# Six gate products of an image moved from VectorE to GpSimd in a triple-gate kernel

**Profiler page.** The page is one execution under the profiler, slowest core; times in us unless marked ns, Lnnn a source line. Parts: engine busy times, 40 slices in busy tenths (PEclk is TensorE's granted clock), DMA queues, the critical chain, the costliest instruction groups (busy, mean ns, idle before and its releaser), DMA issues.

```text
span 2855.0 us, 56345 instructions
## 1 busy us (share of the span) xinstructions
PE 1881.4 (66%) x18900; PEld 1248.1 (44%) x18900; DVE 2672.2 (94%) x2447; ACT 1977.8 (69%) x2303; POOL 2224.0 (78%) x1273
## 2 busy tenths in 40 slices
PE   4665466456544567677777777777777767777674
PEld 4664466456444334344343443343434434343341
DVE  7999999999998699999999999999999999999997
ACT  5777677767766367767777677767677677776774
POOL 8999999999997366767767777777776776767777
PEclk8887788778776667766667667776676666766675
DMA  9999889979980058888888888888888888888885
GB/s 335 410 354 323 298 300 324 317 281 320 323 298 12 7 199 300 297 296 285 300 302 294 290 292 296 299 296 285 289 299 301 289 287 302 295 293 288 292 288 209
DMA packets 250054, 811.13 MB, mean 284 GB/s; under 512 B 47866, under 2 KB 53284, under 8 KB 249892
## 3 DMA queue, kind: packets, MB, share of 16 engines
q1 hardware_dynamic: 220504, 797.70, 80.2%
q10 hardware_dynamic: 29388, 10.92, 1.4%
HBM read 532.19 MB, written 276.34 MB: 283 GB/s over the span
## 4 chain that ended last, share of the span: by engine, by line
POOL 54%; issue 28%; DVE 11%; PE 3%; ACT 1%; POOLq 1%; ACTq 0%; DMA 0%; DVEq 0%; SPq 0%
POOL image L443 30%; POOL scaled L402 16%; POOL fold L406 3%; DVE scaled L766 3%; DVE cmax_b L749 2%; POOL ws_parts L432 2%; DVE wmax L744 2%; DVE gates_ps L667 1%; POOL gate_ws L436 1%; PE conv_ps L872 1%; DVE wmax L679 1%; POOL pix L384 1%; DVE normed L684 1%; DVE gates_ps L663 1%; PE csum_ps L863 1%
## 5 line engine op out<-in xcount | busy, mean ns | idle before, releaser
L443 POOL TENSOR_TENSOR image<-image,scaled 128x1024 f32<-128x1024 f32 x499 | 1175.9, 2362 | 487.6 <-DVE scaled L766 486.3
L588 ACT ACTIVATE scaled<-image,small 128x1024 f32<-128x1024 f32 x502 | 620.5, 1236 | 365.5 <-POOL image L443 365.5
L521 ACT ACTIVATE normed<-image,small 128x1024 f32<-128x1024 f32 x512 | 629.9, 1231 | 174.3 <-issue 92.8
L744 DVE TENSOR_REDUCE wmax<-normed 128x8 f32<-128x1024 f32 x512 | 614.2, 1200 | 121.6 <-ACT normed L521 121.4
L491 ACT ACTIVATE normed<-image,small 128x1024 f32<-128x1024 f32 x512 | 589.2, 1151 | 76.4 <-issue 15.6
L749 DVE TRANSPOSE_TENSOR_REDUCE cmax_b<-normed 128x32 f32<-128x1024 f32 x512 | 631.4, 1233 | 0.0
L402 POOL TENSOR_TENSOR scaled<-image 128x1024 f32<-128x1024 f32 x256 | 603.9, 2370 | 33.1 <-DVE wmax L679 30.2
L766 DVE TENSOR_TENSOR scaled<-gates_ps,scaled 128x1024 f32<-128x1024 f32 x502 | 596.0, 1188 | 11.6 <-ACT scaled L588 10.1
L863 PE MATMUL csum_ps<-normed,mean_strip 128*32 128x128 f32 x8192 | 445.2, 352 | 237.0 <-ACT normed L521 199.8
L667 DVE SCALAR_TENSOR_TENSOR gates_ps<-image,small,gates_ps 128x1024 f32<-128x1024 f32 x480 | 592.1, 1277 | 0.0
L973 PE MATMUL gates_ps<-pix,gw_stack 54*128 54x512 bf16 (+2 forms) x1024 | 428.2, 504 | 190.1 <-DVE scaled L766 180.0
(11 more groups left out here) (98 smaller groups left out, 1332.1 us busy)
## 6 DMA issues: line engine op xcount, KB each, us to landing
image<-in_x SPq DMA_DIRECT2D x256, 1024.0 KB, 7.3
out<-image SPq DMA_DIRECT2D x512, 512.0 KB, 3.8
image<-in_x SPq DMA_DIRECT2D x480, 512.0 KB, 5.0
kept_pools<-pools ACTq DMA_DIRECT2D x16, 384.0 KB, 2.4
pools<-kept_pools SPq DMA_DIRECT2D x16, 384.0 KB, 4.7
pix<-via_s ACTq DMA_DIRECT2D x240, 12.0 KB
bands<-via_lines SPq DMA_DIRECT2D x1, 2688.0 KB, 12.8
via_s<-ws_parts ACTq DMA_DIRECT2D x64, 24.0 KB, 2.4
```

Of the source, the lines that this page charges most:

```text
L443: pool.tensor_tensor(image[:, r, f, :], image[:, r, f, :], scaled_unit(s, last), ALU.add).then_inc(added, 1)
L521: act.activation(normed[:, f, :], image[:, k, f, :], ACT.Identity, scale=col(A, f), bias=col(D, f)).then_inc(normed_ready, 1)
L588: act.activation(scaled_unit(s, last), image[:, r, f, :], ACT.Identity, scale=col(A3, f), bias=col(D3, f)).then_inc(scaled_ready, 1)
L744: dve.tensor_reduce(wmax[:, f, k * ROWS:(k + 1) * ROWS], normed[:, f, :].rearrange("p (r w) -> p r w", w=W), AX.X, ALU.max)
```

**Timings so far.**

| what | value |
|---|---|
| time, median of 3 runs | 2855.53 us (2855.34 to 2859.2) |
| the profiled execution's own time | 2856.72 us |
| span of its profile | 2855.0 us |
| mean granted TensorE clock | 0.715 of full speed |
| VectorE (DVE) busy | 2672.2 us, 94% |
| GpSimd (POOL) busy | 2224.0 us, 78% |
| ScalarE (ACT) busy | 1977.8 us, 69% |
| TensorE (PE) busy | 1881.4 us, 66% |
| DMA | 811.13 MB, mean 284 GB/s |
| adds of x on GpSimd (L443) | 499, 2362 ns each |
| products on VectorE (L766) | 502, 1188 ns each |
| scales on ScalarE (L588) | 502, 1236 ns each |

**Reference program.**

```python
def _zpool(z):
    return jnp.stack([z.max(axis=1), z.mean(axis=1)], axis=1)
def _gate(z, w, b):
    return sigmoid(_conv7(_zpool(z), w, b))
...
x_norm = (x - mean) * rsqrt(var + EPS) * bn_w + bn_b
x1 = transpose(x_norm, (0, 2, 1, 3))
o1 = transpose(_gate(x1, wH, bH) * x1, (0, 2, 1, 3))
x2 = transpose(x_norm, (0, 3, 2, 1))
o2 = transpose(_gate(x2, wW, bW) * x2, (0, 3, 2, 1))
o3 = _gate(x_norm, wS, bS) * x_norm
return x + gamma * (o1 + o2 + o3) / 3.0
```

**Change tried.** In every image but the last, the product of units 1, 4, 15, 18, 21 and 24 is GpSimd's. ScalarE first copies the unit's gate sum from PSUM to `gates_sb` (which takes the place of `fold2`, used in the first sweep alone); GpSimd multiplies it in place with the scaled unit and then adds it to x. There is one such buffer, so the copy waits for the add of the moved unit before. The scale of unit s + 2 waits for GpSimd's product of unit s, not for its add, and the gate sum of unit s + 2 for the copy. The counts of the remaining products are adapted.

```diff
--- before.py
+++ after.py
@@ -77,6 +77,7 @@
     H_CONV = {14 + n: range(2 * n, 2 * n + 2) for n in range(TAPS)}
     H_SIGMOID = max(H_CONV) + 1
     FILL = UNITS - LEAD
+    ON_POOL = (1, 4, 15, 18, 21, 24)
     assert max(SIGMOID) < UNITS - 3 and min(POOLS) > min(S_MEAN) and min(EARLY) > max(SIGMOID) - UNITS
 
 
@@ -110,6 +111,7 @@
 
         gate_ws = sb("gate_ws", [P, (C + W) // 2])
         ws_parts = sb("ws_parts", [P, PARTS, (C + W) // 2], BF16)
+        gates_sb = fold2[:, :, :].rearrange("p b x -> p (b x)")
         pools = sb("pools", [P, 3, C])
         wmax = sb("wmax", [P, HALVES, H])
         cmax_b = sb("cmax_b", [P, HALVES, WBLOCKS, QROWS, COLS])
@@ -205,6 +207,8 @@
         gates_ready = sem("gates_ready")
         scaled_ready = sem("scaled_ready")
         gated = sem("gated")
+        gates_out = sem("gates_out")
+        pool_gated = sem("pool_gated")
         added = sem("added")
         dve_added = sem("dve_added")
 
@@ -235,6 +239,18 @@
         def dve_adds(s):
 
             return sum(d < s for d in DVE_ADDS)
+
+        def on_pool(s, last):
+
+            return s in ON_POOL and not last
+
+        def pool_units(j, s, last=False):
+
+            return j * len(ON_POOL) + (0 if last else sum(p < s for p in ON_POOL))
+
+        def dve_units(j, s, last=False):
+
+            return j * (UNITS - len(ON_POOL)) + s - (0 if last else sum(p < s for p in ON_POOL))
 
         def gate_image(j, part):
 
@@ -439,8 +455,15 @@
 
             def add_x(j, s, last=False):
                 r, f = divmod(s, 2)
-                pool.wait_ge(gated, unit(j, r, f) + 1)
-                pool.tensor_tensor(image[:, r, f, :], image[:, r, f, :], scaled_unit(s, last), ALU.add
+                if on_pool(s, last):
+                    pool.wait_ge(gates_out, pool_units(j, s) + 1)
+                    pool.wait_ge(scaled_ready, unit(j, r, f) + 1)
+                    pool.tensor_tensor(gates_sb, gates_sb, scaled[:, f, :], ALU.mult).then_inc(pool_gated, 1)
+                    pool.wait_ge(pool_gated, pool_units(j, s) + 1)
+                else:
+                    pool.wait_ge(gated, dve_units(j, s, last) + 1)
+                product = gates_sb if on_pool(s, last) else scaled_unit(s, last)
+                pool.tensor_tensor(image[:, r, f, :], image[:, r, f, :], product, ALU.add
                                    ).then_inc(added, 1)
 
             def steps(j, last=False):
@@ -583,10 +606,21 @@
                     act.wait_ge(c_summed, unit(N, 0, 0))
                 elif last and before in DVE_ADDS:
                     act.wait_ge(dve_added, dve_adds(before) + 1)
+                elif not (first and before < 0) and on_pool(before % UNITS, last and before >= 0):
+                    act.wait_ge(pool_gated, pool_units(j, before) + 1 if before >= 0 else pool_units(j - 1, before + UNITS) + 1)
                 elif not first or before >= 0:
                     act.wait_ge(added, unit(j, 0, before) + 1 - (dve_adds(before) if last else 0))
                 act.activation(scaled_unit(s, last), image[:, r, f, :], ACT.Identity,
                                scale=col(A3, f), bias=col(D3, f)).then_inc(scaled_ready, 1)
+
+            def gates_to_sbuf(j, s, first=False):
+
+                r, f = divmod(s, 2)
+                act.wait_ge(gates_ready, unit(j, r, f) + 1)
+                if not (first and s == ON_POOL[0]):
+                    i = ON_POOL.index(s)
+                    act.wait_ge(added, unit(j, 0, ON_POOL[i - 1]) + 1 if i else unit(j - 1, 0, ON_POOL[-1]) + 1)
+                act.activation(gates_sb, gates_ps[:, f, :], ACT.Identity).then_inc(gates_out, 1)
 
             def sigmoid_h(m, first=False):
                 act.wait_ge(h_conv, m + 1)
@@ -614,6 +648,8 @@
                     if goes(TURNED, s, fill, last):
                         csum_leaves(gate_image(j, TURNED[s]), TURNED[s], fill)
                     if not fill:
+                        if on_pool(s, last):
+                            gates_to_sbuf(j, s, first)
                         scale(j, s // HALVES, s % HALVES, first, last)
                     if goes(TURNED, s, fill, last):
                         take_pools(gate_image(j, TURNED[s]), TURNED[s], fill)
@@ -774,7 +810,7 @@
                         wmax_unit(m, k, f, fill)
                         if not turned:
                             cmax_unit(m, k, f)
-                    if not fill:
+                    if not fill and not on_pool(s, last):
                         gate_unit(j, s // HALVES, s % HALVES, last)
                     if turned:
                         take_s_max(gate_image(j, TURNED[s]), TURNED[s], fill)
@@ -782,7 +818,7 @@
                             cmax_unit(m, k, f)
                     if last and s in DVE_ADDS:
                         r, f = divmod(s, HALVES)
-                        dve.wait_ge(gated, unit(j, r, f) + 1)
+                        dve.wait_ge(gated, dve_units(j, s, last) + 1)
                         dve.tensor_tensor(image[:, r, f, :], image[:, r, f, :], scaled_unit(s, last), ALU.add
                                           ).then_inc(dve_added, 1)
 
@@ -955,7 +991,7 @@
                 for f in range(HALVES):
                     ends[f].then_inc(picked, 1)
 
-            def spread(j, r, f, first=False):
+            def spread(j, r, f, first=False, last=False):
 
                 g = r // GTILES
                 if r == 0 and f == 0:
@@ -965,7 +1001,11 @@
                 if r % GTILES == 0 and f == 0:
                     pe.wait_ge(s_rows[g % 2], 2 * 16 * (j * (GROUPS // 2) + g // 2 + 1))
                 if not (first and r == 0):
-                    pe.wait_ge(gated, unit(j, r, f) - 1)
+                    i, before = (j, 2 * r + f - 2) if r else (j - 1, UNITS + f - 2)
+                    if on_pool(before, last and r):
+                        pe.wait_ge(gates_out, pool_units(i, before) + 1)
+                    else:
+                        pe.wait_ge(gated, dve_units(i, before, last and r) + 1)
                 rows = KROWS if r == 0 else KSAME if r % GTILES else KBOTH
                 for q in range(QUADS):
                     px = (r % GTILES) * TPX + q * QPX
@@ -989,7 +1029,7 @@
                         csum_unit(m, k, f, fill)
 
                     if s + 1 < UNITS and not fill:
-                        spread(j, (s + 1) // 2, (s + 1) % 2, first)
+                        spread(j, (s + 1) // 2, (s + 1) % 2, first, last)
                     if s + 1 == UNITS and not last:
                         spread(j + 1, 0, 0, fill)
                     if s in EARLY and not (last and EARLY[s][0] == UP):
```

**Forecast.** VectorE was taken to set the pace, GpSimd to bound units 15 to 24; 4 x 0.65 + 2 x 0.8 = 4.2 us an image, 63 us over 15, less about 8, gave 2800 us (range 2765 to 2838).

**Effect.** Change in run time: +0.22%.

With the change the kernel took 2865.4 us (median of 17 runs, 2860.62 to 2871.64), and the kernel before, run beside it, 2859.07 us. The ratio is 1.0022, 95% interval [1.0014, 1.003]: about 6 us slower. The forecast was 2800 us. The profiled execution has a span of 2862.9 us at a granted clock of 0.715, as before.

What follows compares the result with a forecast made beforehand.

Steps and rivals of the forecast that it cites:

- VectorE sets the pace, at 3.39 us a unit, and a product left out frees 1.11 us: Second sweep: VectorE takes a new unit every 3.39 us; 90 products taken away at 1.11 us each would be 100 us.
- GpSimd's product costs as much as its add: Moved units: each product added to GpSimd is priced like its add, two of which back to back took 4.70 us.
- Units 1 and 4 stand before idle stretches of GpSimd ... 0.8 us each: Units 1 and 4: GpSimd has room, but a scale held up by the late add delays the normalise; saving 0.8 us each.
- 0.65 us for each of these four: Units 15, 18, 21, 24: GpSimd becomes the bound, about 9.5 us per three units against 10.17, leaving 0.65 us each.
- 8 us for backlog running into GpSimd's other work: Steps with GpSimd's normalise and split: backlog from the moved products runs into them, about 8 us taken off the saving.
- The rival way to slower: Every moved unit: GpSimd stands still for a ScalarE pass, three units take 10.7 us, +48 us; slower by over 0.2%: 0.11.

**Why the prediction was wrong.**

The prediction was that moving six gate products an image from VectorE to GpSimd brings 2800 us, 55 us less than before. The change made the kernel about 6 us slower (ratio 1.0022).

**The main cause is one copy's place in ScalarE's order.** ScalarE's copy of unit 1's gate sum, which the change adds, waits for TensorE in each of the 15 images, for 4.07 to 6.39 us: for units 0 and 1 the sum has an extra part (the H gate, 2.2 us more of TensorE for each) and comes late. The scale and the normalise behind it, which need no gate sum, wait with it, and VectorE then waits for the normalised unit, 3.35 us in the traced image. That copy alone, put into the kernel before with nothing moved, cost 33.3 us (2889.0 against 2855.7 us), 2.2 us an image. Taking unit 1 out of the change gave 2828.02 us, 28 us faster than before. Leaving it in but issuing its copy one step later gave 2833.75 us. The Trainium skill, "PSUM — Partial Sum Buffer", section "Engine vs sequencer instructions", says that the queues of ScalarE, VectorE and GpSimd are strict FIFO; the trace agrees: the scale behind the copy had all that it waits for at 1719.58 us, when GpSimd's add of unit 31 ended, and ScalarE still stood idle until the copy started at 1722.83.

**VectorE sets the pace, at 3.39 us a unit, and a product left out frees 1.11 us: right as far as it went.** In the trace, where a product is gone, VectorE's next maximum over W starts 1.15 us after its maximum over C (1775.24 and 1776.39), and before, with a product between them, 2.27 us after it (1729.34 and 1731.61).

**GpSimd's product costs as much as its add: right.** The products took 2368 ns, the adds 2365. The Trainium skill, "GPSIMD Engine Reference", section "Performance versus the Vector engine", measured an add on GpSimd as 1.96 times as long as on VectorE at 2048 elements; here, at 1024 and with one input of VectorE's product in PSUM, the products took 2368 and 1193 ns, 1.98 times.

**"Units 1 and 4 stand before idle stretches of GpSimd ... 0.8 us each": the step that failed.** It looked at the room on GpSimd and priced ScalarE's copy as one more pass, without asking what the copy waits for. A scale waits for an image unit and a free buffer, which are early; a copy of the gate sum waits for TensorE, on which only VectorE had waited before, and late in its step. Unit 1 cost 2.2 us an image instead of saving 0.8 (the ratios 1.0022 with it and 0.9905 without it differ by 33 us in 15 images), and unit 4 saved about 0.36, by two kernels whose intervals overlap. GpSimd's idle stretches did not hold the work of both units either: with the copy of unit 1 issued one step later, GpSimd's second operation for unit 1 made the scale of unit 4 late, and VectorE waited 1.20 to 1.64 us there in each of the 15 images.

**"0.65 us for each of these four", units 15, 18, 21 and 24: the right mechanism, too large.** GpSimd did become full there, four operations in 9.42 us for three units (products at 1777.02 and 1786.44), where the forecast took about 9.5. But a kernel that moves these four alone saved 22.2 us, 1.48 us an image and not 2.6. The term took GpSimd's rate inside the row and left out its ends: from the product of unit 15 to that of unit 24 GpSimd took 28.66 us (1777.02 to 1805.68), 1.8 us less than the 30.46 between the adds of these units before, but from the add of unit 14 to that of unit 26 only 1.57. In the traced image VectorE lost 0.96, 0.67 and 0.58 us behind units 18, 21 and 24: GpSimd's late adds held up ScalarE's scale, by 0.46 and 1.24 us at units 18 and 21, and TensorE's late sum held up the copy, by 0.92 and 1.90 us at units 18 and 24. So the wait that the prediction did not ask for is here too; how much of the missing 1.1 us it takes is open. Moving units 15, 18 and 21 saved as much as the four (21.6 us), and moving 15, 19 and 23 saved 31.0 us. The forecast's 8 us for backlog running into GpSimd's other work were not measured by themselves.

**The rival way to slower** had GpSimd wait for a ScalarE pass of 1.2 us at every moved unit, 2903 us. GpSimd did wait for ScalarE's scale, 35.2 us over all 90 products, but in 15 waits, all at unit 1, of 2.3 us on average: the scale stood behind the late copy. Before the other 75 products the profile shows no wait for ScalarE.

The sum with the measured terms, in us an image: 1.48 (four dense products) + 0.36 (unit 4) - 2.2 (unit 1) = -0.36, times 15 images = 5.4 us slower, against about 6 measured. The 2.2 is measured by itself, by the copy alone in the kernel before; the 0.36 is the difference of two kernels.

**What to carry to other kernels.**

When work moves to another engine, list what each added instruction waits for, and not only how long it takes: on an engine that works in order, one instruction with a late input delays everything behind it, and here a copy of 1.0 us cost 2.2 us an image on an engine that was idle 30% of the time. Put such an instruction as late in the order as its user allows. When an engine near its limit is given more, try fewer pieces, wider apart: three products every fourth unit saved 31 us, three every third 22, and a fourth nothing more. Here the wider row also missed the units whose copies wait, so try which pieces as well as how far apart.

**What the runs showed of the hardware that was not expected.**

More float32 work on GpSimd did not lengthen VectorE's operations, though GpSimd was busy for 84% of a 500 us window and VectorE for 90%: VectorE's product (one input in PSUM) took 1193 ns against 1188 before, its maximum over W 1204 against 1200, GpSimd's add 2365 against 2362. From 1150 us on in the changed kernel, 55 single products of VectorE that ran while GpSimd was idle took 1.19 us on average, and so did 110 that ran wholly beside GpSimd's operations. GpSimd had almost no add without VectorE at work, so for its own durations there is only the first comparison. ScalarE's plain copy of 128 x 1024 out of PSUM took 1.02 us, less than its scale of the same size out of SBUF, 1.24 us.
